# A state kept without its zero quarters and a causal mask moved off TensorE, in a two-layer vision kernel

**Profile.** One profiled execution on the slowest core, in us unless ns is written; L12 is line 12 of the kernel. 1 busy time (PEld: TensorE's weight loads), 2 busy tenths in 40 slices (PEclk: granted clock), 3 DMA queues, 4 the chain that ended last, 5 costly groups with the idle time before them and its releaser, 6 DMA issues.

```text
span 5819.3 us, 72802 instructions
## 1 busy us (share of the span) xinstructions
PE 4984.2 (86%) x18904; PEld 2364.3 (41%) x18904; DVE 3798.5 (65%) x6321; ACT 2726.8 (47%) x4698; POOL 1786.8 (31%) x1976
## 2 busy tenths in 40 slices
PE   4899789998499978999849997899984999789998
PEld 1343444444133344444413334444441333444444
DVE  5554578784655467878465546887846554678784
ACT  3344455553334445555333444555533344455553
POOL 0000255454000025555300003554530000355553
PEclk8899789999689979999968997999996999799999
DMA  2000000000100000000010000000001000000000
GB/s 80 1 0 0 3 10 7 14 8 13 72 1 0 0 2 10 7 14 8 15 70 1 0 0 2 10 7 14 8 17 68 1 0 0 3 10 7 14 8 19
DMA packets 23206, 76.21 MB, mean 13 GB/s; under 512 B 3280, under 2 KB 3792, under 8 KB 20816
## 3 DMA queue, kind: packets, MB, share of 16 engines
q1 hardware_dynamic: 22992, 73.75, 3.6%
HBM read 40.19 MB, written 25.17 MB: 11 GB/s over the span
## 4 chain that ended last, share of the span: by engine, by line
PE 67%; DVE 16%; issue 9%; ACT 5%; POOL 2%; DMA 1%; DVEq 0%; ACTq 0%; SPq 0%; POOLq 0%
PE ps L448 15%; PE ps L611 9%; PE ps L598 7%; PE ps L533 6%; PE ps L421 4%; PE ps L395 4%; PE ps L432 4%; PE ps L695 2%; DVE ps L1516 2%; DVE arena L1438 2%; PE ps L690 2%; PE ps L541 2%; PE ps L369 1%; PE ps L708 1%; DVE arena L1649 1%
## 5 line engine op out<-in xcount | busy, mean ns | idle before, releaser
L448 PE MATMUL ps<-arena 128*97 128x512 f32 x2048 | 1058.7, 600 | 31.3 <-ACT arena L1120 31.3
L1120 ACT ACTIVATE arena<-ps 128x512 f32<-128x512 f32 x1024 | 606.8, 596 | 834.2 <-PE ps L432 831.9
L1516 DVE SCALAR_TENSOR_TENSOR ps<-arena,vec,ps 128x512 f32<-128x512 f32 x1344 | 922.0, 749 | 70.1 <-ACT ps L1023 60.7
L1447 DVE TENSOR_REDUCE maxes<-ps 128x1 f32<-128x512 f32 x1024 | 674.5, 687 | 436.7 <-PE ps L395 429.2
L1346 POOL TENSOR_TENSOR x_sample<-x_sample,arena 128x512 f32 x96 | 121.6, 1267 | 2092.8 <-ACT arena L1111 2092.8
L845 ACT ACTIVATE arena<-ps 128x384 f32<-128x384 f32 x768 | 371.4, 484 | 659.8 <-PE ps L664 490.6
L533 PE MATMUL ps<-x_sample,w_in 128*128 (+2 forms) x1344 | 646.0, 620 | 1.8 <-ACT arena L1009 1.8
L598 PE MATMUL ps<-x_sample,w_in 128*128 (+1 forms) x1152 | 555.4, 624 | 17.7 <-DVEq L1653 15.9
L611 PE MATMUL ps<-arena,w_out 128*128 128x512 f32 x1152 | 525.6, 607 | 22.3 <-DVE arena L1865 22.3
L1274 POOL TENSOR_TENSOR arena<-arena 128x384 f32<-128x384 f32 x256 | 292.9, 1144 | 787.0 <-ACT arena L845 787.0
L448 PEld LDWEIGHTS ps<-arena 128*97 128x97 f32 x2048 | 326.8, 165 | 351.0 <-ACT arena L1120 146.3
(11 more groups left out here) (192 smaller groups left out, 7735.7 us busy)
## 6 DMA issues: line engine op xcount, KB each, us to landing
x_sample<-x SPq DMA_DIRECT2D x12, 2048.0 KB, 13.5
out<-x_sample SPq DMA_DIRECT2D x96, 256.0 KB, 2.0
w_in<-win SPq DMA_DIRECT2D x4, 2496.0 KB, 23.9
arena<-arena SPq DMA_DIRECT2D x64, 128.0 KB, 2.3
arena<-wproj SPq DMA_DIRECT2D x4, 576.0 KB, 18.5
w_out<-wout SPq DMA_DIRECT2D x1, 1152.0 KB, 7.7
kf<-consts SPq DMA_DIRECT2D x1, 618.5 KB, 3.7
arena<-wqkv SPq DMA_DIRECT2D x4, 108.0 KB, 17.1
```

What stands on the lines that cost most here:

```text
L448: mm = nc.tensor.matmul(ps[0:97, bass.ds(out_bank(qb), 1), :].rearrange("p a n -> p (a n)"), v_t[:, st - 1, :], p_sb[:, (st - 1) % 4, :], ...
L1120: nc.scalar.activation(p_sb[:, st % 4, :], ps[:, st % 2, :], ACT.Exp, scale=QK ** -0.5).then_inc(s["exps"], 1)
L1447: V.tensor_reduce(maxes[:, n // NB, n % NB:n % NB + 1], ps[:, 2 + n % 2, :], AX.X, ALU.max)\
L1516: ins = V.scalar_tensor_tensor(shaped(acc[:, t, :], ROWS, W) if last else bank, pre[:, t, dy:dy + ROWS, dx:dx + W], vec[:, V_CW + 9 * t + ...
```

**Starting point.**

- time, median of 3 runs: 5820.68 us (5820.56 to 5820.87)
- profiled execution: time, span: 5821.12 us, 5819.3 us
- busy: PE, DVE, ACT, POOL: 4984.2 us (86%), 3798.5 (65%), 2726.8 (47%), 1786.8 (31%)
- PE instructions: 18904
- chain that ended last: PE, DVE, issue, ACT, POOL: 67%, 16%, 9%, 5%, 2%

**Reference program.**

```python
Lmat = jnp.exp(dA_cs[:, :, :, None, :] - dA_cs[:, :, None, :, :])
causal = jnp.tril(jnp.ones((CHUNK, CHUNK), bool))
att = jnp.einsum('bcihn,bcjhn->bcijh', Ch, Bh) * Lmat * dtc[:, :, None, :, :]
att = jnp.where(causal[None, None, :, :, None], att, 0.0)
y_intra = jnp.einsum('bcijh,bcjhp->bcihp', att, xc)
decay_to_end = jnp.exp(dA_cs[:, :, -1:, :] - dA_cs)
states = jnp.einsum('bcjhn,bcjh,bcjhp->bchpn', Bh, decay_to_end * dtc, xc)
chunk_decay = jnp.exp(dA_cs[:, :, -1, :])
def step(carry, inp):
    st, dec = inp
    new = carry * dec[:, :, None, None] + st
    return (new, carry)
...
y_inter = jnp.einsum('bcihn,bcih,bchpn->bcihp', Ch, jnp.exp(dA_cs), prev_states)
...
y = _chunk_scan(x, dt, A, Bm, Cm) + D[None, None, :, None] * x
...
y = (y - mu) / jnp.sqrt(var + EPS) * norm_w + norm_b
y = y * z
out = y @ out_proj_w.T
```

**Modification.** The state loses its zero quarters: a pair of heads is stored as 128 x 64, one head above the other. The product of the state with C is made per head, on 64 rows and 64 columns of the array; the decay of the state (GpSimd) and its update (VectorE, now one instruction) shrink to the stored size. The -1e30 product is dropped. Instead ScalarE clamps the decay's exponent at zero (Relu of its negative, in place in PSUM) before the exponential, and GpSimd multiplies C·B by a 0/1 triangle once a chunk, on which VectorE's product now waits. The orders of all four engines are rearranged.

```diff
--- before.py
+++ after.py
@@ -220,8 +220,8 @@
         x_w = shaped(take(4 * HP * HD), 2, HP, 2, HD)
         scratch = shaped(take(4 * TB), 4, TB)
         c_dup = take(TB)
-        state = shaped(take(NT * P), NT, P)
-        st_dec = shaped(take(HP * P), HP, P)
+        state = shaped(take(NT * HD), NT, HD)
+        st_dec = shaped(take(HP * HD), HP, HD)
         small = shaped(take(2 * (P + NS)), 2, P + NS)
         cs_diag = shaped(take(NT * TB, BF16), NT, TB)
         cs_neg = shaped(take(2 * TB, BF16), 2, TB)
@@ -247,7 +247,7 @@
         scores exps pv_done recip_ready recip_spread recip_copied normed skip_relu proj_mm proj_taken x1_added
         beta_mm beta_ready w_scaled z_kept gated row0_mm row0_done top_clear bottom_clear state_clear attw_loaded
         pj_mm pj_read0 pj_read1 centre_done centre_last conv_done tap_ready tap_added silu_done carried bc_dup
-        small_mm small_copied xt_mm xdt_ready e_mm exp_done xw_ready cd_ready sdec_ready att_ready
+        small_mm small_copied small_masked clamped xt_mm xdt_ready e_mm exp_done xw_ready cd_ready sdec_ready att_ready
         y_mm y_read st_mm state_done extra_mm heads_ready
         row_ready dt_abs sp_exp sp_ln dt_ready da_ready parts_ready diag_ready
         sum1_ready y_centred sq_ready sq_taken var_read root_done rs_ready y_scaled zb_ready out_read
@@ -460,15 +460,15 @@
 
 
 
-        PE_AT = ("a0 s e0 x m1 e1 e2 Z0",
-                 "a1 e0 y d x w e1 e2 Z1",
-                 "a6 s e0 y e1 a2 x e2 w a3 Z2 Z3",
-                 "e0 x a4 e1 y e2 w a5 Z4",
-                 "s e0 x y e1 R e2 w",
-                 "y e0 z0 e1 x w Z5 e2 z1",
-                 "s e0 x y e1 T w z2 e2 z3",
-                 "e0 z4 z5 x e1 y e2 w o0",
-                 "y o1 w o2")
+        PE_AT = ("s e0 a0 x e1 m1 e2 a1 d Z0",
+                 "e0 x y w e1 a6 e2 Z1",
+                 "s e0 y e1 a2 Z2 x e2 a3 w",
+                 "Z3 x Z4 e0 a4 e1 y e2 w a5",
+                 "s e0 y x e1 R e2 w",
+                 "e0 y e1 z0 e2 x w z1",
+                 "s Z5 x e0 y e1 w T z2 e2 z3",
+                 "e0 z4 x z5 y e1 w o0 e2",
+                 "o1 y w o2")
         SEQ = [n for names in PE_AT for n in names.split() if n[0] in "mdaTRzo"]
         U_AT, M_AT, C_AT = 2, 3, 5
         AHEAD = [n for n in SEQ if n[0] in "adT"]
@@ -657,14 +657,8 @@
             pe.wait_ge(s["exp_done"], ONE + 3 * NU * G + e)
             bank = ps[:, 2, 0:HP * CH]
             diag = cs_diag[0:R3, pairs, tok]
-            if par == 2:
-                mm = nc.tensor.matmul(bank, kb[0:R3, B_SEL:B_SEL + P], diag, start=True, stop=True)
-            else:
-                nc.tensor.matmul(bank, cs_neg[0:R3, par, tok], diag, start=True, stop=False)
-                mm = nc.tensor.matmul(bank, kb[:, B_ID:B_ID + P],
-                                      kb[:, B_BIG:B_BIG + CH].unsqueeze(1).broadcast_to([P, HP, CH]),
-                                      start=False, stop=True)
-            mm.then_inc(s["e_mm"], 1)
+            left = kb[0:R3, B_SEL:B_SEL + P] if par == 2 else cs_neg[0:R3, par, tok]
+            nc.tensor.matmul(bank, left, diag, start=True, stop=True).then_inc(s["e_mm"], 1)
 
         def turn_x_pe(pe, G, u):
 
@@ -685,10 +679,13 @@
             pe.wait_ge(s["state_done"], ONE + NU * G + max(u - 1, 0))
             if u < 2:
                 pe.wait_ge(s["state_clear"], ONE + 2 * b + 2)
+            own(pe)
             y = [ps[:, YB, t * CH:(t + 1) * CH] for t in range(HP)]
             for t in range(HP):
-                nc.tensor.matmul(y[t], state[:, HP * hf + t, :], c_dec[:, d, t, :], start=(t == 0), stop=False,
-                                 skip_group_check=True)
+                for par in range(2):
+                    rr = slice(64 * par, 64 * par + 64)
+                    nc.tensor.matmul(y[t][rr, :], state[rr, HP * hf + t, :], c_dec[rr, d, t, :], start=(t == 0),
+                                     stop=False, skip_group_check=True)
             pe.wait_ge(s["att_ready"], ONE + NU * G + u + 1)
             for t in range(HP):
                 for par in range(2):
@@ -841,8 +838,13 @@
 
                 for name in ("y_mm", "cd_ready", "sdec_ready"):
                     act.wait_ge(s[name], ONE + NU * G + max(u - 1, 0))
-            dst = grow[:, d, :, :] if par == 2 else decay[:, d, par, :, :]
-            nc.scalar.activation(dst, shaped(ps[:, 2, 0:HP * CH], HP, CH), ACT.Exp).then_inc(s["exp_done"], 1)
+            bank = shaped(ps[:, 2, 0:HP * CH], HP, CH)
+            if par == 2:
+                nc.scalar.activation(grow[:, d, :, :], bank, ACT.Exp).then_inc(s["exp_done"], 1)
+                return
+            nc.scalar.activation(bank, bank, ACT.Relu, scale=-1.0).then_inc(s["clamped"], 1)
+            act.wait_ge(s["clamped"], ONE + 2 * NU * G + 2 * u + par + 1)
+            nc.scalar.activation(decay[:, d, par, :, :], bank, ACT.Exp, scale=-1.0).then_inc(s["exp_done"], 1)
 
         def small_act(act, G, c):
 
@@ -932,15 +934,15 @@
             act.wait_ge(s["z_kept"], ONE + NT * it.b + t + 1)
             act.sem_inc(s[f"pj_read{it.bank(name)}"], 1)
 
-        ACT_AT = ("h a0 p0 e0 p1 k0 e1 p2 q0 q1 e2 s a1 q2 p3 Z0",
-                  "k1 e0 p4 e1 p5 e2 Z1",
-                  "d e0 a6 q3 k6 q4 s e1 e2 a2 p6 f a3 k2 Z2",
-                  "Z3 k3 e0 q5 e1 v0 a4 v1 e2 Z4",
-                  "l p7 r e0 e1 v2 s a5 e2 v3",
-                  "e0 e1 v4 z0 k4 e2 z1 k5 Z5",
-                  "e0 s e1 v5 T v6 z2 e2 n0 z3 z4",
-                  "e0 z5 n1 e1 e2 n2 v7",
-                  "S0 n3 n4 S1 n5 n6 S2 S3 S4 S5 n7 S6")
+        ACT_AT = ("h e0 p0 p1 a0 e1 p2 s e2 q0 a1 Z0 k0 k1 q1 p3 p4",
+                  "e0 q2 e1 e2",
+                  "d e0 a6 k6 p5 q3 p6 Z1 e1 a2 s e2 k2 a3 q4 Z2 k3 Z3 q5",
+                  "e0 f a4 e1 v0 p7 Z4 e2",
+                  "l v1 r s e0 v2 e1 v3 e2 a5 v4",
+                  "e0 e1 z0 k4 e2 v5 z1",
+                  "k5 Z5 e0 s T e1 n0 e2 z2 n1 v6",
+                  "S0 z3 z4 e0 z5 e1 n2 e2 n3",
+                  "v7 n4 S1 S2 n5 n6 S3 S4 S5 S6 n7")
 
         def block_act(act, b, i):
             G = b * NB + i if isinstance(i, int) else act.snap(b * NB + i)
@@ -1262,6 +1264,12 @@
                                     we_t[:, heads].unsqueeze(2).broadcast_to([P, 2 * HP, HD]), ALU.mult)\
                 .then_inc(s["xw_ready"], 1)
 
+        def mask_pool(pool, G, c):
+
+            pool.wait_ge(s["small_copied"], ONE + NC * G + c + 1)
+            nc.gpsimd.tensor_tensor(small[:, c % 2, 0:P], small[:, c % 2, 0:P], kf[:, K_TRI:K_TRI + CH],
+                                    ALU.mult).then_inc(s["small_masked"], 1)
+
         def cdec_pool(pool, G, u):
 
             c, d = u // 2, u % 2
@@ -1282,18 +1290,18 @@
             if u < 2:
                 pool.wait_ge(s["state_clear"], ONE + 2 * b + 2)
             nc.gpsimd.tensor_tensor(st_dec, state[:, HP * hf:HP * hf + HP, :],
-                                    grow[:, d, :, CH - 1:CH].broadcast_to([P, HP, P]), ALU.mult)\
+                                    grow[:, d, :, CH - 1:CH].broadcast_to([P, HP, HD]), ALU.mult)\
                 .then_inc(s["sdec_ready"], 1)
 
-        POOL_AT = ("k c x q1 s",
-                   "x c s q2",
-                   "q3 x q4 c q5 s",
-                   "c v0 x s",
-                   "v1 y0 x c v2 s v3 y1",
+        POOL_AT = ("k m c x s",
+                   "c x q1 s",
+                   "q2 m x q3 c q4 q5 s v0",
+                   "x c s",
+                   "y0 v1 m v2 c v3 x s",
+                   "c x s v4",
+                   "m v5 y1 c y2 x v6 s",
                    "c x s",
-                   "v4 x c v5 s v6",
-                   "c x s v7",
-                   "y2 y3")
+                   "v7 y3")
 
         def block_pool(pool, b, i, step):
             G = b * NB + i if isinstance(i, int) else pool.snap(b * NB + i)
@@ -1306,6 +1314,8 @@
                         xw_pool(pool, G, u)
                     elif k == "c":
                         cdec_pool(pool, G, u)
+                    elif k == "m":
+                        mask_pool(pool, G, u // 2)
                     elif k == "s":
                         sdec_pool(pool, b, G, u)
                     elif k == "y":
@@ -1594,7 +1604,7 @@
 
         def att_dve(dve, G, u):
             c, d = u // 2, u % 2
-            dve.wait_ge(s["small_copied"], ONE + NC * G + c + 1)
+            dve.wait_ge(s["small_masked"], ONE + NC * G + c + 1)
             dve.wait_ge(s["exp_done"], ONE + 3 * NU * G + 3 * u + 2)
             a = decay[:, d, :, :, :].rearrange("p a b c -> p (a b) c")
             V.tensor_tensor(a, a, small[:, c % 2, 0:P].unsqueeze(1).broadcast_to([P, 2 * HP, CH]), ALU.mult)\
@@ -1616,11 +1626,8 @@
             hf = u % 2
             dve.wait_ge(s["st_mm"], ONE + NU * G + u + 1)
             dve.wait_ge(s["sdec_ready"], ONE + NU * G + u + 1)
-            for par in range(2):
-                rr = slice(64 * par, 64 * par + 64)
```

(23 more changed lines are left out.)

**Effect.** New time over old: 0.9846, so faster.

The changed kernel takes 5728.93 us (median of four runs, 5726.18 to 5740.87) against 5820.77 us. The ratio is 0.9846, with a 95% interval of 0.9833 to 0.9858: 92 us faster. The profiled execution took 5726.18 us.

What follows compares the result with a forecast made beforehand. The prediction put TensorE first, busy 87.5 of 95 us a block, with the chain of waits half TensorE, half VectorE. Both lose some 2.5 us a block, times 32 blocks = 80 us: 5740 us, range 5670 to 5805.

Steps and rivals of the forecast that it cites:

- the new orders: Rearranged orders of the engines: expected to keep the waits as they are, with no gain of their own.
- The strongest way to the other side: Eight of sixteen clamps exposed before exponentials, 0.65 us each: block grows 2.6 us, about 5900 us; unlikely, slower overall 0.12.
- long products between the decay products: TensorE's new order places long products between most decay products, so exposed clamps were held to be unlikely.
- TensorE's saving: TensorE, second stage: dropped mask products less the costlier state product leave 1.8 to 2.9 us saved a block.
- sixteen dropped products: Mask products removed from TensorE: 0.18 us each on the chain, 2.9 us a block.
- the dearer state product: State's product on TensorE as six quarter products: 0.81 us against 0.67, costing at most 1.1 us a block.
- VectorE's 2.8 us a block: One state addition of 128 rows replaces two of 64 rows, 352 ns each, eight times a block.
- the chain of waits: Steady block, second stage: runs half through TensorE, half through VectorE, so a gain needs both shorter.
- 32 blocks of 2.5 us: Whole kernel: both chain engines lose some 2.5 us in each of 32 blocks, 80 us in all.

Runs made afterwards that it cites:

- the small state with the old mask: Changed kernel with its new orders and small state, but the -1e30 product on TensorE, no clamp, no GpSimd mask: 5778.07 us, ratio 0.9918.

**Why the time came out as predicted, and the reasons did not.**

The 5740 us predicted and the 5728.9 us measured are close, but that is in good part luck: of the three terms behind the forecast, the savings on TensorE and on VectorE were put too high, and the new orders, put at nothing, brought most of the gain.

**The main cause is the new orders.** The prediction expected them to keep the waits as they are and gave them no gain of their own. In sum the waits did stay (27.8 us in four blocks before, 26.6 after), but that the orders gain nothing is the step that failed. The kernel before with only its four orders exchanged took 5755.9 us, 65 of the 92 us gained. The new work in the old orders took 5835.6 us, 15 us slower than before. With the new work in place, the orders are worth 5835.6 - 5728.9 = 107 us. In four steady blocks TensorE then waits 26.6 us and not 36.1, and its busy time falls from 352.5 to 341.0 us for the same 1737 instructions. The mean granted clock rose from 0.96 to 0.98. By an estimate that is 6 to 7 of the 11.5 us: with the -1e30 product put back, alone or with the old mask as a whole, a steady block of one and the same kernel kept TensorE busy 2.3 to 2.7 us longer at 0.95 than at 0.98, so 1.5 to 1.8 us for a step of 0.02, four times. The clock does not carry the whole: where it is 0.98 in both, a steady block takes 96.0 us before and 93.2 with only the orders exchanged, 2.8 of the 3.8 us that the whole change gains there (92.2 us).

**The new work is the smaller part.** In the new orders it brings the last 27 us (5755.9 to 5728.9), with a mean clock of 0.909 over the whole execution in both. In a steady block at 0.98 the small state with the old mask gains nothing (93.3 us beside 93.2), and the mask's move off TensorE gains 1.1 us.

**The strongest way to the other side was real.** The prediction named it: clamps exposed between a decay product and its exponential, because the next product needs the same bank. In the old orders TensorE waits 20.2 us for those exponentials in four blocks, against 8.6 us before, and that takes back what the dropped products give. In the new orders it waits 7.3 us, and the kernel without any clamp is only 7 us faster (5721.5 us), though at a lower clock (0.906 beside 0.909 in the profiled executions). The prediction said that long products between the decay products hide the clamp. That fits, but no run moved those products alone. What it missed is that the old orders would not have hidden the clamp.

**TensorE's saving was put too high.** Predicted were 1.8 to 2.9 us a block, sixteen dropped products at 0.18 us each less the dearer state product. In four blocks the busy time fell by 357.6 - 341.0 = 16.6 us, but much of that is clock and orders. In the old orders, at 0.96 in both, the new work took off 357.6 - 352.5 = 5.1 us, 1.3 a block; in the new orders, in blocks at 0.98, it took off 86.8 - 85.3 = 1.5 us. The sixteen products, put back into the changed kernel, kept TensorE busy 2.16 us longer in a block at 0.98, 0.135 us each and not 0.18. The state product came out as foreseen: the six quarter products take 0.81 us, as the half-wide ones do, where three full ones took 0.67. The page "TensorEngine Tiling (Array Packing)" of the Trainium skill, section "Key Properties", says that different tiles of the array can work in parallel; the trace agrees in so far as six products cost 0.81 us and not twice the 0.67.

**VectorE's 2.8 us a block were mis-sized.** The prediction counted the saved state update beside TensorE's saving, since it read the chain of waits as half TensorE and half VectorE. That reading was off: from 995 to 1090 us in the kernel before, the chain spends some 56 us on TensorE and 23 on VectorE. With the update doubled again the kernel took 5775.9 us, which looks like a confirmation. But TensorE's waits grew by only 1.5 us in four blocks, 0.4 a block; the rest is TensorE's busy time at a lower clock. Being on the chain did not make VectorE's time count in full: the blocks last as long as TensorE works and waits.

**The blocks were counted too evenly.** The forecast was 32 blocks of 2.5 us. Blocks 1 to 5 of a sample gained 19.3 us together, 3.9 each, the last two and the end 6.2, block 0 nothing, and the stretch ahead of it lost 1.4: 23.9 us a sample, some 95 in all. Too small a gain in the steady blocks and too many of them met in the sum.

**What stays open.** No single engine's order was exchanged alone, so which move in them counts isn't shown. Nor is it shown why 0.35 us more on VectorE eight times a block brings the lower clock, nor why the old work in the new orders falls on a clock of 0.96 in one sample and 0.97 in the next. At 0.98 in both, TensorE's busy time in a block of the old work fell from 88.1 to 86.8 us with the orders alone; why isn't shown either.

**What to carry to other kernels.**

Where hand-written orders interleave several engines, try new orders on the old work and new work in the old orders before either is credited. Check the sum "busy plus waits" of the bounding engine for each variant: here it gave four blocks to within 1.4 us for eight kernels, while the chain of waits suggested a gain on VectorE of which TensorE's waits show 0.4 us a block. An ablation that changes the granted clock measures the clock as well; set like clock against like clock, block by block.

**What the hardware showed that was not expected.**

The clock's share of such small changes. After a stop of 4.01 us TensorE's next twelve instructions took 1.54 us, against 0.87 us for the same ones elsewhere in the block: the granted clock was 1.00 from 985 to 990 us, ahead of the stop, and 0.50 from 993.9 to 997.0, behind it, 2.4 and 1.2 GHz. The page "TensorE: Matmul & The Clock Gate" of the Trainium skill, section "Part 1: The HAM clock gate", says that the throttled state is the default and that activity releases it; this trace agrees, the low clock following the longest stop of the block. So long a stop is not needed: in the kernel before the clock was 0.51 from 1002.5 to 1006.0 us, behind three stops of 2.21, 1.18 and 1.11 us. What was not expected is how little it takes: 0.35 us more on VectorE eight times a block, or sixteen clamps fewer on ScalarE, took the first sample's blocks from 0.98 to 0.96 and cost TensorE 5.7 and 6.6 us in four blocks. And one execution held both: with the small state and the old mask, the same 1801 instructions took 352.5 us of TensorE in one sample and 359.2 in the next.
